# Pair attention's mask moved to TensorE's accumulation; expert index, first bias and shift of the routed layers handled elsewhere

### What is the reference?

```python
# third layer: 32 pairs of 64-token blocks make 64 x 64 attentions
x_proj = relu(einsum('bxd,ed->bxe', x, W) + b)
y_proj = relu(einsum('byd,ed->bye', y, W) + b)
scores = einsum('bxd,byd->bxy', x_proj, y_proj)
scores = where(y_mask[:, None, :], -inf, scores)
out = einsum('bxy,byd->bxd', softmax(scores), y)
...
# third layer, feed-forward: 8 experts, 2 of them for each token
h = gelu(einsum('bsd,edf->bsef', x, w1) + b1)
expert_out = einsum('bsef,efd->bsed', h, w2) + b2
out = layernorm(einsum('bse,bsed->bsd', gate_probs, expert_out)) * ln_g + ln_b
...
# fourth layer, feed-forward: 8 experts, at most cap = 1280 rows each
h = silu(einsum('ecd,edf->ecf', xe, W1)) * einsum('ecd,edf->ecf', xe, W3)
ye = einsum('ecf,efd->ecd', h, W2)
```

### Which lines change?

Pair attention: the mask `neg` is written into the scores' PSUM bank by a product with the identity, and the four score products accumulate on it; VectorE's addition and `s1` go, and maximum and exponentials read PSUM. TensorE waits for the previous step's exponentials before it writes the bank.

Experts: SyncE reads one table entry a chunk (the base) and divides it by the stride to get the expert; the fourth layer's slot stride becomes cap + 128. In l2e, VectorE reads the expert ahead of the copy of x, once, and copies that expert's bias columns to a ring, and ScalarE reads no table. The addition of the combine's shift to x (128x4096, ahead of l2e) is cut into eight of 128x512, one behind each of chunks 16 to 23.

```diff
 # Router.allot
-V.tensor_scalar(self.line[:, :], self.line[:, :], float(SLOTS), float(E * self.stride), ALU.add, ALU.min)
+V.tensor_scalar(self.line[:, :], self.line[:, :], float(SLOTS), float(E * self.stride - SLOTS), ALU.add, ALU.min)
...
 # slotted_programs, sync
         for q in range(N):
             if q == E:
                 sp.wait_ge(allotted, 1)
+            if q < E:
+                first, e = q * stride, q
+                tile = r.rows_in[first:first + SLOTS, :]
+            else:
+                first = sp.value_load(r.chunk_base[0:1, q - E:q - E + 1], min_val=0, max_val=E * stride - SLOTS)
+                e = first // stride
+                tile = r.rows_in[bass.ds(first, SLOTS), :]
             if q >= ROWS:
-                load_first(q)
-            if q < E:
-                tile = r.rows_in[q * stride:q * stride + SLOTS, :]
-            else:
-                first = sp.value_load(r.chunk_base[0:1, q - E:q - E + 1], min_val=0, max_val=r.rows_in.shape[0] - SLOTS)
-                tile = r.rows_in[bass.ds(first, SLOTS), :]
+                load_first(q, e)
...
 # slotted_programs, scalar
-                e = expert_of(act, q)
...
-                    bias = {"bias": b1[:, columns(e, FC, f, 1)]} if b1 is not None else {}
+                    bias = {"bias": b1c[:, q % RING, f:f + 1]} if b1 is not None else {}
...
 # slotted_programs, vector: copy_x, then stored
+            if b1 is not None:
+                if q == E:
+                    dve.wait_ge(allotted, 1)
+                chosen[q] = expert_of(dve, q)
+                freed(dve, "h_ready", (q - RING + 1) * FC)
+                nc.vector.tensor_copy(b1c[:, q % RING, :], b1[:, columns(chosen[q], FC, 0, FC)]).then_inc(sems["xT_ready"], 1)
             passed(dve, "xT_ps", q + 1)
...
-                e = expert_of(dve, q)
-                nc.vector.tensor_tensor(y[:, q % RING, :], ps_y[q % 2][:, 0:D], b2[:, columns(e, D, 0, D)], ALU.add).then_inc(sems["y_ready"], 1)
+                nc.vector.tensor_tensor(y[:, q % RING, :], ps_y[q % 2][:, 0:D], b2[:, columns(chosen.pop(q), D, 0, D)], ALU.add).then_inc(sems["y_ready"], 1)
...
             stored(q - 1)
+            if between is not None:
+                between(q)
...
 # Combine
+    def shift(self, dve, q):
+
+        if not self.is_quad(q):
+            return
+        at = slice(4 * q, 4 * q + 4)
+        dve.wait_ge(self.s["gated"], 2)
+        self.nc.vector.tensor_tensor(self.core.x[:, at, :], self.core.x[:, at, :], self.lnp[:, 1, :].unsqueeze(1).broadcast_to([P, 4, D]), ALU.add
+                                     ).then_inc(self.s["shifted"], 1)
...
 # pair_programs
+            pe.wait_ge(s["neg_ready"], 2)
+            reused(pe, s["p_ready"], c * G)
+            nc.tensor.matmul(ps_s[:, :], core.ident[:, :], neg[:, c * G:(c + 1) * G, :].rearrange("p g k -> p (g k)"), start=True, stop=False)
             pe.wait_ge(s["yp_ready"], c + 1)
             pe.wait_ge(s["xp_ready"], c + 1)
-            reused(pe, s["sum_max"], 2 * c - 1)
             for g in range(G):
                 at = slice(g * P, (g + 1) * P)
-                last = nc.tensor.matmul(ps_s[:, at], xp[:, c % 2, at], yp[:, c % 2, at], start=True, stop=True)
+                last = nc.tensor.matmul(ps_s[:, at], xp[:, c % 2, at], yp[:, c % 2, at], start=False, stop=(g == G - 1))
...
-                nc.scalar.activation(p[:, g, :], s1[:, g, :], ACT.Exp, bias=nmx[:, g:g + 1], accum_out=den[:, c % 2, g:g + 1]
+                nc.scalar.activation(p[:, g, :], ps_s[:, g * P:(g + 1) * P], ACT.Exp, bias=nmx[:, g:g + 1], accum_out=den[:, c % 2, g:g + 1]
...
-            V.tensor_tensor(s1[:, :, :], ps_s[:, :].rearrange("p (g k) -> p g k", g=G), neg[:, c * G:(c + 1) * G, :], ALU.add
-                            ).then_inc(s["sum_max"], 1)
-            dve.wait_ge(s["sum_max"], 2 * c + 1)
-            V.tensor_reduce(nmx[:, :], s1[:, :, :], AX.X, ALU.max, negate=True).then_inc(s["sum_max"], 1)
+            V.tensor_reduce(nmx[:, :], ps_s[:, :].rearrange("p (g k) -> p g k", g=G), AX.X, ALU.max, negate=True).then_inc(s["sum_max"], 1)
...
 # pairs_to_end
+        stride = cap + SLOTS
```

More of the change, by code:

```diff
@@ L1126, in allot @@
         self._step(dve, V.tensor_tensor(self.line[:, :], self.line[:, :], self.starts[:, :], ALU.add))
-        self._step(dve, V.tensor_scalar(self.line[:, :], self.line[:, :], float(SLOTS), float(E * self.stride), ALU.add, ALU.min))
+        self._step(dve, V.tensor_scalar(self.line[:, :], self.line[:, :], float(SLOTS), float(E * self.stride - SLOTS), ALU.add, ALU.min))
         V.tensor_copy(r.chunk_base[:, :], self.line[0:1, :]).then_inc(s["allotted"], 1)
@@ L1422, in slotted_programs @@
     y = ph.sb("y", [P, RING, D])
+    b1c = ph.sb("b1c", [P, RING, FC]) if b1_dram is not None else None
+    per_x = 2 if b1_dram is not None else 1
     ps_x = [ph.ps(f"ps_x{k}", [P, 512]) for k in range(2)]
@@ L1464, in sync, with load_first @@
     def sync(sp, rows_ready, allotted):
-        def load_first(q):
-            e, k = expert_of(sp, q), q % ROWS
+        def load_first(q, e):
+            k = q % ROWS
             freed(sp, "h_ps", (q - ROWS + 1) * FC)
@@ L1472, in sync @@
         for q in range(ROWS):
-            load_first(q)
+            load_first(q, q)
         rows_ready(sp)
@@ L1477, in sync @@
                 sp.wait_ge(allotted, 1)
-            if q >= ROWS:
-                load_first(q)
-            if q < E:
-                tile = r.rows_in[q * stride:q * stride + SLOTS, :]
-            else:
-                first = sp.value_load(r.chunk_base[0:1, q - E:q - E + 1], min_val=0, max_val=r.rows_in.shape[0] - SLOTS)
-                tile = r.rows_in[bass.ds(first, SLOTS), :]
+            if q < E:
[5 more added lines that the diff above has]
+                tile = r.rows_in[bass.ds(first, SLOTS), :]
+            if q >= ROWS:
+                load_first(q, e)
             freed(sp, "y_ready", 2 * (q - ROWS + 1))
@@ L1492, in turn @@
             passed(pe, f"in{q % ROWS}", per_chunk * (q // ROWS + 1))
-            freed(pe, "xT_ready", q - 1)
+            freed(pe, "xT_ready", per_x * (q - 1))
             nc.tensor.transpose(ps_x[q % 2][:, 0:SLOTS], rows[:, q % ROWS, 0:D], core.ident[:, :]).then_inc(sems["xT_ps"], 1)
@@ L1499, in hidden @@
             if f == 0:
-                passed(pe, "xT_ready", q + 1)
+                passed(pe, "xT_ready", per_x * (q + 1))
             freed(pe, "h_ready", (q - 1) * FC + f + 1)
@@ L1529, in tensor, with scalar @@
             before = e
-    def scalar(act, allotted):
+    def scalar(act):
         nc.scalar.preload_act_table(act_func)
-        if b1 is not None:
-            passed(act, "w_in", 16 * w_dmas)
         for q in range(N):
-            if b1 is not None:
-                if q == E:
-                    act.wait_ge(allotted, 1)
-                e = expert_of(act, q)
             for f in range(FC):
@@ L1549, in scalar, with vector @@
                     nc.scalar.activation(sT[:, f, :], ps_h[f][:, 0:SLOTS], act_func).then_inc(sems["s_ready"], 1)
-    def vector(dve, allotted):
+    def vector(dve, allotted, between=None):
+        chosen = {}
         def gated(q, f):
@@ L1580, in vector @@
             passed(dve, "w_in", 16 * w_dmas)
-            dve.wait_ge(allotted, 1)
         copy_x(0)
@@ L1604, in psum_free @@
     def psum_free(pe):
-        passed(pe, "xT_ready", N)
+        passed(pe, "xT_ready", per_x * N)
         passed(pe, "h_ready", N * FC)
         passed(pe, "y_ready", 2 * N)
-    end = {"w_in": 16 * w_dmas, "xT_ps": N, "xT_ready": N, "h_ps": N * FC, "h_ready": N * FC, "y_ps": N, "y_ready": 2 * N}
+    end = {"w_in": 16 * w_dmas, "xT_ps": N, "xT_ready": per_x * N, "h_ps": N * FC, "h_ready": N * FC, "y_ps": N, "y_ready": 2 * N}
     end.update({f"in{k}": per_chunk * len(range(k, N, ROWS)) for k in range(ROWS)})
@@ L1715, in prepare, with gain @@
         pool.memset(self.eps_once[:, :], LN_EPS).then_inc(self.s["filled"], 1)
-    def shift(self, dve):
+    def gain(self, dve):
         V, s = self.nc.vector, self.s
@@ L1722, in shift @@
             V.tensor_scalar(self.lnp[:, k, :], self.lnp[:, k, :], self.core.gates[:, self.gate:self.gate + 1], None, ALU.mult).then_inc(s["gated"], 1)
-        dve.wait_ge(s["gated"], 2)
-        V.tensor_tensor(self.core.x[:, :, :], self.core.x[:, :, :], self.lnp[:, 1, :].unsqueeze(1).broadcast_to([P, NT, D]), ALU.add
-                        ).then_inc(s["shifted"], 1)
+    def shift(self, dve, q):
[5 more added lines that the diff above has]
+                                     ).then_inc(self.s["shifted"], 1)
     def scale(self, act, t):
@@ L1779, in update @@
         pool.wait_ge(s["gated"], 2)
-        pool.wait_ge(s["shifted"], 1)
+        pool.wait_ge(s["shifted"], q + 1)
         pool.wait_ge(s["normed"], 4 * q + 4)
@@ L2057, in pair_programs @@
     xp = ph.sb("xp", [P, 2, G * P])
-    s1 = ph.sb("s1", [P, G, P])
     nmx = ph.sb("nmx", [P, G])
@@ L2200, in exponent @@
                 return
```

(27 more changed lines are left out.)

### What did one profiled run look like?

How to read it: one execution, slowest core, us unless ns; L and a number is a source line. 1 busy time by engine, 2 the same in 40 slices (tenths; PEclk the granted TensorE clock), 3 DMA queues, 4 the chain that set the end, 5 groups by cost and what they waited for, 6 DMA issues and landing times.

```text
span 1528.9 us, 39431 instructions
## 1 busy us (share of the span) xinstructions
PE 1168.2 (76%) x12350; PEld 983.7 (64%) x12350; DVE 960.3 (63%) x2996; ACT 784.5 (51%) x2054; POOL 837.9 (55%) x1103
## 2 busy tenths in 40 slices
PE   2888882972888859877438987598888972999991
PEld 1666762861776647656438887366666662999991
DVE  3788882217899967668732222488778874555554
ACT  2676661321788835455226665566555651333333
POOL 0365766342777713375754443576888885333334
PEclk9999995895899989978559999699999995999996
DMA  5222310734233266051126666500000301677775
GB/s 144 88 101 95 95 40 29 208 116 138 98 110 100 72 267 233 12 174 38 52 69 178 179 178 179 141 2 2 16 17 17 102 23 43 210 233 229 227 227 166
DMA packets 144391, 177.76 MB, mean 116 GB/s; under 512 B 18986, under 2 KB 94268, under 8 KB 144192
## 3 DMA queue, kind: packets, MB, share of 16 engines
q1 hardware_dynamic: 133504, 154.22, 32.9%
q0 software_dynamic: 10688, 21.06, 4.0%
HBM read 119.16 MB, written 57.23 MB: 115 GB/s over the span
## 4 chain that ended last, share of the span: by engine, by line
PE 26%; POOL 8%; issue 7%; DVE 6%; SPq 4%; DMA 3%; ACT 3%; POOLq 0%; DVEq 0%; ACTq 0%
PE l3e_ps_h L1502 4%; PE l3e_ps_h L1504 4%; PE l3e_ps_y L1513 4%; POOL l_rows_in L1080 3%; DMA l2e_rows<-l_rows_in 2%; PE l2e_ps_h L1502 2%; PE l3a_ps_kv L2546 2%; PE l3a_ps_ym L2617 2%; PE l2e_ps_y L1513 1%; POOL l3a_cms L2439 1%; PE l3a_ps_q L2530 1%; SPq L1483 1%; SPq L1468 1%; DVE x L686 1%; POOL l3a_nvt L2456 1%
## 5 line engine op out<-in xcount | busy, mean ns | idle before, releaser
L1549 ACT ACTIVATE l3e_sT<-l3e_ps_h 128x128 f32<-128x128 f32 x284 | 78.8, 278 | 134.2 <-PE l3e_ps_h L1504 129.9
L1594 POOL DMA_INDIRECT l_rows_out<-l3e_y,l3e_target x71 | 68.8, 970 | 137.9 <-DVE l3e_y L1577 131.7
L1546 ACT ACTIVATE l2e_hT<-l2e_ps_h,l2e_b 128x128 f32<-128x128 f32 x284 | 101.2, 368 | 83.8 <-PE l2e_ps_h L1502 72.3
L1558 DVE TENSOR_TENSOR l3e_hT<-l3e_sT,l3e_ps_h 128x128 f32<-128x128 f32 x284 | 81.8, 288 | 85.3 <-ACT l3e_sT L1549 70.5
L1594 POOL DMA_INDIRECT l_rows_out<-l2e_y,l2e_target x71 | 68.9, 971 | 91.9 <-DVE l2e_target L1571 79.4
L1502 PE MATMUL l2e_ps_h<-l2e_xT,l2e_w 128*128 128x128 f32 x568 | 111.5, 280 | 0.5 <-DVE l2e_xT L1565 0.5
L1502 PE MATMUL l3e_ps_h<-l3e_xT,l3e_w 128*128 128x128 f32 x568 | 111.0, 277 | 0.5 <-DVE l3e_xT L1565 0.5
L1504 PE MATMUL l3e_ps_h<-l3e_xT,l3e_w 128*128 128x128 f32 x568 | 110.6, 277 | 0.0
L1513 PE MATMUL l2e_ps_y<-l2e_w,l2e_hT 128*128 (+1 forms) x568 | 110.2, 277 | 0.0
L1513 PE MATMUL l3e_ps_y<-l3w_w,l3e_hT 128*128 (+1 forms) x568 | 109.3, 275 | 0.0
L1502 PEld LDWEIGHTS l2e_ps_h<-l2e_xT,l2e_w 128*128 128x128 f32 x568 | 89.6, 199 | 0.8 <-DVE l2e_xT L1565 0.8
(11 more groups left out here) (550 smaller groups left out, 3756.4 us busy)
## 6 DMA issues: line engine op xcount, KB each, us to landing
l3e_w<-in_L_ffn_W SPq DMA_DIRECT2D x142, 256.0 KB
l2e_w<-in_L_ffn_w SPq DMA_DIRECT2D x79, 256.0 KB, 4.4
l_rows_in<-l1f_empty SPq DMA_DIRECT2D x34, 528.0 KB, 7.4
l1a_side<-in_fside_Bx16xSxS SPq DMA_DIRECT2D x32, 512.0 KB, 3.5
l0e_w<-in_L_ffn_w SPq DMA_DIRECT2D x32, 256.0 KB, 3.1
l_rows_in<-l0a_fill_rows SPq DMA_DIRECT2D x15, 528.0 KB, 2.7
l_rows_out<-l0a_fill_rows SPq DMA_DIRECT2D x12, 512.0 KB, 3.6
l2e_rows<-l_rows_in SPq DMA_DIRECT2D x71, 66.0 KB
```

The costliest lines, as they stand in the source:

```text
L1546: nc.scalar.activation(hT[:, q % 2, f, :], ps_h[f][:, 0:SLOTS], act_func, **bias).then_inc(sems["h_ready"], 1)
L1549: nc.scalar.activation(sT[:, f, :], ps_h[f][:, 0:SLOTS], act_func).then_inc(sems["s_ready"], 1)
L1558: nc.vector.tensor_tensor(hT[:, q % 2, f, :], sT[:, f, :], ps_h[f][:, SLOTS:2 * SLOTS], ALU.mult).then_inc(sems["h_ready"], 1)
L1594: pool.indirect_dma_start(out=r.rows_out, out_offset=bass.IndirectOffsetOnAxis(ap=target[:, q % RING:q % RING + 1], axis=0), in_=y[:, q % ...
```

### How long did it take before?

| what | value |
|---|---|
| median of 3 runs | 1522.02 us (1521.98 to 1524.61) |
| profiled execution | 1530.68 us, span 1528.9 us |
| busy: PE / DVE / ACT / POOL | 1168.2 / 960.3 / 784.5 / 837.9 us |
| scatter of l2a, POOL L1080 | 64 of 1038 ns |
| l2e products, PE L1502 and L1513 | 568 each, 111.5 and 110.2 us |
| last scatter of l2a issued / first transpose of l2e | 783.92 / 788.22 us |
| l3e products, PE L1502, L1504, L1513 | 568 each, 111.0, 110.6 and 109.3 us |

### Did it help?

New time over old: 0.984, so faster.

The kernel after takes 1498.9 us (median of 4 runs, 1497.13 to 1502.58) against 1523.32 us before: the ratio is 0.984, interval 0.9815 to 0.9865, or 24 us less. The profiled executions took 1498.81 us after and 1530.68 us before. The latter lies 7 us above its own median, so the two traces differ by more (31.8 us of span) than the kernels do.

The account below looks back on a forecast made before the run. The prediction took the kernel as a series of stages, with SyncE's queue pacing the third layer's experts and VectorE's chain pair attention: 1522 - 12 (experts) - 4 (pair attention) = 1506 us, range 1498 to 1514.

Parts of the forecast that it names:

- 12 us in the third layer's experts: Third layer's experts: SyncE falls from 2.19 to about 1.6 us a chunk; 14 us idle less 2 us charged leaves 12.
- 4 us in pair attention: Pair attention: the mask's addition leaves VectorE's chain, eight times 0.7 us, less what GpSimd caps, gives 4 us.
- the 14 us of idle time is the most that can come back: Third layer's experts: TensorE, busy 124 of 138 us, idles for late rows; those 14 us cap the gain.
- The charge of 2 us on VectorE: Third layer's experts: VectorE's earlier expert read and eight additions of about half a microsecond cost 2 us.
- eight times 0.7 us: Pair attention: each of eight steps paced by VectorE's chain loses the mask's addition, 0.69 us, before GpSimd's cap.
- SyncE sets the pace of the third layer's experts: Third layer's experts: SyncE issues a chunk's weights every 2.19 us without waiting; TensorE needs only 1.90 us.
- the division is cheap: SyncE in the third layer's experts: one division replaces a table read of some 0.7 us and costs far less.
- the strongest way to a slower kernel: SyncE's division takes above 1 us, its pace becomes 2.5 us over 63 chunks, kernel 1538 us; chance of slower 0.06.
- the fourth layer's experts gave nothing: Fourth layer's experts: TensorE is busy 200.4 of 201 us and bounds them, so no gain there.

### Why the prediction held in its total and not in its terms

1506 us were forecast, 1498 to 1514 as the range; 1498.9 us were measured, 0.9 us inside the lower end. The two terms of the sum were 12 us in the third layer's experts and 4 us in pair attention, 16 us in all; 24 were measured.

**The main cause is SyncE's program in the third layer's experts, as forecast.** Before, SyncE read two table entries for each of 63 chunks and needed 2.19 us a chunk, while TensorE needs 1.90; one read and a division need 1.66. With SyncE's part alone added, the kernel before took 1506.9 us against 1525.4 on the same chip, 18.5 of the change's 24 us. With SyncE's part alone taken out, the kernel after took 1520.8 us, and the experts 153.8 us from first to last chunk, as they did before (154.1). With one unused read more a chunk in the kernel after, SyncE's pace was 2.2 us, that of the chunks rose from 1.90 to 2.3, and the kernel took 1535.7 us. VectorE's and ScalarE's own table reads were not the cause: with both in place and SyncE's part in, TensorE was busy 117.75 of 118 us. Their removal was never run alone; the experts took 134.8 us with these reads and 133.3 in the whole change, so it is worth 1.5 us at most by these two traces.

**The size of that term was wrong: 12 us forecast, 19 to 21 measured** (154.1 us became 134.8 with SyncE's part alone and 133.3 in the whole). The step that failed is "the 14 us of idle time is the most that can come back". TensorE's idle time was no upper bound here. Between 804 and 942 us its 1064 instructions before took 124.05 us, 116.6 ns each, and between 796.5 and 914 us after 1053 took 117.50 us, 111.6 ns each. That hides 1064 x 5.0 ns = 5.3 us. Part of it is that a transpose behind a wait counts 0.33 us instead of 0.27 (62 of them took 299 ns on average, and 273 after: 1.6 us); the rest was not traced. And in the stage's first 16 us TensorE got through 120 of them instead of 108, worth 1.3 us. 14 + 5.3 + 1.3 is 20.6. The two paces that the prediction itself read give nearly all of it at once: 63 x (2.19 - 1.90) is 18 us, and with the mean distance of the transposes, 154.1 / 70 = 2.20 us, 70 x 0.30 is 21.

**The charge of 2 us on VectorE was wrong.** It reads the expert ahead of the copy of x and makes eight additions of 0.68 us among the chunks, and TensorE is busy 117.50 of 117.50 us through all of it: none of the 2 us can be seen.

**The term of pair attention was wrong: 4 us forecast, none that can be measured.** With the mask on TensorE alone the kernel took 1524.96 us against 1525.41 (ratio 0.9992, 0.997 to 1.0014), and with the mask back on VectorE the kernel after took 1498.4 us, where it takes 1498.9 with the mask on TensorE. (The first interval just admits 4 us, but the trace of that kernel does not: see below.) The forecast multiplied VectorE's 0.7 us by eight steps. But the stage ends with GpSimd's 64 scatters, one each 1.27 us or so: 63 distances are 80 us, and the first and last scatter stood 86.4 us apart before. Of the difference one long scatter is 3.6 us, and three waits of 0.88 us instead of 0.30 make 1.7. So a shorter step of VectorE could give back 1.7 us and an earlier first scatter. The profile after shows both, 2 us each at most, but in one execution. With the mask on TensorE alone, two scatters still waited (1.15 and 0.92 us), the first and last stood 86.3 us apart, and the medians show nothing. The failed step is the "eight times 0.7 us": GpSimd's eight scatters need 10.2 us of the 10.8 us that each of the first steps took before, and behind those steps they follow each other without a wait, so there was little for VectorE to give.

**What the prediction did not see is the addition of the shift to x**, 128x4096 on VectorE, which ran while GpSimd scattered. The prediction priced its eight pieces and gave nothing for the long operation that went. It looks off the path, as the experts' first transpose came 14.4 us behind its end. But one scatter took 4.5 us beside it instead of 0.97, in each of the three kernels that had it whole and in none of the five that had it split. With the addition split, and nothing else changed, the kernel took 1520.6 us against 1523.8 (ratio 0.9977, 0.9961 to 0.9993). This is about what stood in the sum under pair attention's name, 4 us, and that was luck: the gain that was missed filled the place of the one that did not come. What is left of the miss of 7 us is the experts' term, 7 to 9 us too small.

**Right** were: SyncE sets the pace of the third layer's experts, falls to about 1.6 us a chunk (1.66 measured), and leaves TensorE as the bound at 1.90; the division is cheap (a step with read and division takes 1.15 us, one with a read alone took 1.09), so that the strongest way to a slower kernel did not come; and the fourth layer's experts gave nothing, since TensorE bounds them (200.55 of 201 us busy after, 200.37 before).

### What carries over to other kernels?

Where an issuing engine waits for nothing and the compute engine waits for data, compare their paces per item and multiply the difference by the items; the idle time of the compute engine in a window counted too little here (14 us, where 19 to 21 came). A table read into a register cost the issuing engine 0.54 us, so derive a second index from the first if it is one operation away. A long elementwise operation that is off the path by its dependences can still hold up another engine that is on it: look at what else runs in its span, here GpSimd's scatters.

### What did the runs show of the hardware that was not expected?

- An operation of VectorE with both inputs in SBUF held up an indirect DMA of GpSimd that was issued inside it, until 0.84 to 0.85 us behind its own end: an addition of 4.43 us made the scatter take 4.54 to 4.55 us instead of 0.97 (three kernels of three), and a comparison of 0.68 us made it take 1.45 us (six kernels) or 1.16 (two). Beside a row maximum of 0.69 us, with one input in SBUF, a scatter took its 0.97 us, and so it did when issued inside a product of 128x32 numbers with two inputs in SBUF that took 0.27 us. The Trainium skill, "SBUF — State Buffer", section "Who interferes with whom", states that a VectorE instruction with two SBUF inputs contends with a GpSimd instruction that reads SBUF; by that rule the scatter, whose slots lie in SBUF, has to wait, and the trace agrees. The same section of the Trainium skill reports a probe in which tensor_tensor did not stall a DMA; here, with the scatter at 4.55 us, it did, and the measurement decides. Which of the scatter's accesses waited no run here shows.
- On SyncE a table read with its checks cost 0.54 us (1.69 against 1.15 us from rows to weights), a division by a constant that is no power of two about 0.06 us (1.15 against 1.09 us from one issue to the next, each with one read between).
- Some issues on SyncE's queue took 1.3 to 1.9 us instead of 0.33, five of them 14 to 15 us apart in the run with an extra read; the cause was not tried.
